# Attention octets re-cut: four heads over 512 queries instead of eight heads over 256

### Which function is being tuned?

```python
x = x + attn(ada_ln(x) @ Wq + bq, kv0) @ Wp + bp                                  # layer 0, 77 keys
x = x + g_msa * (attn(rope(q(x)), rope(k(x)), v(x), mask) @ attn_out_W)            # layer 1, self
x = x + g_x * (attn(ln_mod(x) @ cq_W, cond_tokens @ ck_W, cond_tokens @ cv_W) @ co_W)  # 77 keys
x = x + g_mlp * (gelu(ln_mod(x) @ mlp_W1 + mlp_b1) @ mlp_W2 + mlp_b2)

def attn(q, k, v, mask):
    s = einsum('bqhd,bkhd->bhqk', q, k) * HD ** -0.5    # masked keys get a very low score
    return einsum('bhqk,bkhd->bqhd', softmax(s), v)
```

### Which lines change?

An octet becomes four heads, one side of one width half, over all 512 queries of the half. Matmuls of scores, picks and products have 512 columns instead of 256, and there are half as many of them. The maximum passes go by width half first and by half of the queries second. The parts of the maximum are turned by width half: each turn now transposes four tiles of 128 instead of two, and its copy is 512 wide. The normalised heads are gathered for two octets, and one 512 wide transpose closes them. The projection of a slot's first 256 queries needs all four octets, so it moves from place 5 of its slot to place 1 of the next.

```diff
-            weights_e = area(19456, 4096).rearrange("p (n i s q) -> p n i s q", n=2, i=GROUPS, s=2)
+            weights_e = area(19456, 4096).rearrange("p (n i q) -> p n i q", n=2, i=GROUPS)
             out_t = area(23552, 1024).rearrange("p (n s) -> p n s", n=2)
...
-            out_s = area(24576, 512).rearrange("p (n s) -> p n s", n=2)
+            out_s = area(24576, 512)
...
-            parts_1 = area(29184, 256, BF16).rearrange("p (h t v) -> p h t v", h=2, t=2)
+            parts_1 = area(29184, 256, BF16).rearrange("p (t v) -> p t v", t=4)
...
-                    h, m, step = k // 2, k % 2, 4 * self.n + k
+                    m, h, step = k // 2, k % 2, 4 * self.n + k
...
-                    nc.vector.tensor_reduce(peaks[:, self.n % 2, h, :, :, 2 * m:2 * m + 2],
+                    nc.vector.tensor_reduce(peaks[:, self.n % 2, m, :, 2 * h:2 * h + 2, :],
...
-                def parts(self, pool, h):
-                    whole = peaks[:, self.n % 2, h]
-                    high, middle, low = (parts_1[:, h].rearrange("p t (i v) -> p i t v", i=GROUPS)
-                                         [:, :, :, 4 * j:4 * j + 4] for j in range(N_PART))
-                    mp0 = 4 * (2 * self.n + h)
-                    pool.wait_ge(max_taken.sem, 4 * self.n + 2 * h + 2)
+                def parts(self, pool, m):
+                    whole = peaks[:, self.n % 2, m]
+                    high, middle, low = (parts_1.rearrange("p t (i v) -> p i t v", i=GROUPS)
+                                         [:, :, :, 4 * j + 2 * m:4 * j + 2 * m + 2] for j in range(N_PART))
+                    mp0 = 4 * (2 * self.n + m)
+                    pool.wait_ge(max_taken.sem, 4 * self.n + 2 * m + 2)
...
                 def scores(self, pe, o):
-                    h, m = o // 2, o % 2
-                    cols = slice(h * Q, (h + 1) * Q)
-                    if m == 0:
-                        wait_evicted(pe, self.turns[h])
+                    m, side = o // 2, o % 2
+                    if side == 0:
+                        wait_evicted(pe, self.turns[m])
                     octet = 4 * self.n + o
                     if octet + 2 < 4 * N:
                         pe.wait_ge(max_taken.sem, octet + 3)
                     else:
                         pe.wait_ge(exp_done.sem, 2 * octet)
                     if self.own:
-                        at = self.u * HALF + h * Q
                         for i in range(GROUPS):
-                            nc.tensor.matmul(ps[:, i, :], ident_bf[:],
-                                             mask_one[:, at:at + Q].rearrange("p (o q) -> p o q", o=1)
-                                             .to_broadcast([P, 2, Q]), start=True, stop=False)
-                    for s in range(2):
-                        for i in range(GROUPS):
-                            rows = slice(32 * i, 32 * i + 32)
-                            nc.tensor.matmul(ps[0:self.keys, i, s * Q:(s + 1) * Q], self.key_rows(rows, m)[:, s, :],
-                                             self.q[rows, m, cols], start=not self.own, stop=False)
-                        for i in range(GROUPS):
-                            rows = slice(32 * i, 32 * i + 32)
-                            last = nc.tensor.matmul(ps[0:self.keys, i, s * Q:(s + 1) * Q],
-                                                    pick_max[rows, 2 * m + s, 0:self.keys], rows_1[rows, self.n % 2, cols],
-                                                    start=False, stop=s == 1 or not self.own)
+                            nc.tensor.matmul(ps[:, i, :], ident_bf[:], mask_one[:, self.u * HALF:(self.u + 1) * HALF],
+                                             start=True, stop=False)
+                    for i in range(GROUPS):
+                        rows = slice(32 * i, 32 * i + 32)
+                        nc.tensor.matmul(ps[0:self.keys, i, :], self.key_rows(rows, m)[:, side, :], self.q[rows, m, :],
+                                         start=not self.own, stop=False)
+                    for i in range(GROUPS):
+                        rows = slice(32 * i, 32 * i + 32)
+                        last = nc.tensor.matmul(ps[0:self.keys, i, :], pick_max[rows, o, 0:self.keys],
+                                                rows_1[rows, m, :], start=False, stop=True)
...
-                    for s in range(2):
-                        for j in range(GROUPS):
-                            last = nc.tensor.matmul(ps[32 * j:32 * j + 32, 4 + o % 2, s * Q:(s + 1) * Q],
-                                                    self.value(8 * m + 2 * j + s), weights_e[0:self.keys, o % 2, j, s, :],
-                                                    start=True, stop=True, skip_group_check=True)
+                    for j in range(GROUPS):
+                        last = nc.tensor.matmul(ps[32 * j:32 * j + 32, 4 + o % 2, :], self.value(8 * m + 2 * j + side),
+                                                weights_e[0:self.keys, o % 2, j, :], start=True, stop=True,
+                                                skip_group_check=True)
                     last.then_inc(pv_done.sem, 1)
 
                 def normalise(self, dve, o):
-                    h, m, at = o // 2, o % 2, 4 * self.n + o
-                    of = out_t[:, o % 2].rearrange("p (s k w d) -> p s k w d", s=2, w=2, d=HD)
-                    inv = inverses[:, o % 2].rearrange("p s (k o) -> p s k o", o=1)
+                    m, side, at = o // 2, o % 2, 4 * self.n + o
+                    of = out_t[:, o % 2].rearrange("p (k w d) -> p k w d", w=2, d=HD)
+                    inv = inverses[:, o % 2].rearrange("p (k o) -> p k o", o=1)
                     dve.wait_ge(pv_done.sem, at + 1)
                     nc.vector.transpose(out_t[:, o % 2], ps[:, 4 + o % 2, :]).then_inc(out_read.sem, 1)
                     dve.wait_ge(out_read.sem, at + 1)
-                    nc.vector.reciprocal(inv, of[:, :, :, 1, 0:1]).then_inc(inverted.sem, 1)
+                    nc.vector.reciprocal(inv, of[:, :, 1, 0:1]).then_inc(inverted.sem, 1)
                     dve.wait_ge(inverted.sem, at + 1)
-                    nc.vector.tensor_tensor(out_s[:, o % 2].rearrange("p (k s d) -> p s k d", s=2, d=HD),
-                                            of[:, :, :, 0, :], inv.to_broadcast([P, 2, Q // 32, HD]), ALU.mult)\
+                    if side == 0 and at >= 2:
+                        dve.wait_ge(normed.sem, at // 2)
+                    nc.vector.tensor_tensor(out_s.rearrange("p (k s d) -> p k s d", s=2, d=HD)[:, :, side, :],
+                                            of[:, :, 0, :], inv.to_broadcast([P, HALF // 32, HD]), ALU.mult)\
                         .then_inc(scaled_ready.sem, 1)
-                    dve.wait_ge(scaled_ready.sem, at + 1)
-                    nc.vector.transpose(heads_out[:, self.n % 2, m, h * Q:(h + 1) * Q], out_s[:, o % 2])\
-                        .then_inc(normed.sem, 1)
+                    if side:
+                        dve.wait_ge(scaled_ready.sem, at + 1)
+                        nc.vector.transpose(heads_out[:, self.n % 2, m, :], out_s).then_inc(normed.sem, 1)
...
             class MaxTurn(Piece):
-                def __init__(self, of, h):
-                    self.of, self.h = of, h
+                def __init__(self, of, m):
+                    self.of, self.m = of, m
 
                 def pe(self, pe):
                     self.unit = take()
-                    pe.wait_ge(max_part.sem, 4 * (2 * self.of.n + self.h) + 4)
+                    pe.wait_ge(max_part.sem, 4 * (2 * self.of.n + self.m) + 4)
                     wait_free(pe, self.unit)
-                    for t in range(2):
+                    for t in range(4):
                         last = nc.tensor.transpose(bank_of(self.unit).bitcast(BF16)[:, t * P:(t + 1) * P],
-                                                   parts_1[:, self.h, t, :], ident_bf[:])
+                                                   parts_1[:, t, :], ident_bf[:])
                     last.then_inc(filled[self.unit[0]].sem, 1)
 
                 def act(self, act):
                     wait_full(act, self.unit)
-                    nc.scalar.activation(rows_1[:, self.of.n % 2, self.h * Q:(self.h + 1) * Q],
-                                         bank_of(self.unit).bitcast(BF16)[:, 0:Q], ACT.Copy)\
+                    nc.scalar.activation(rows_1[:, self.m, :], bank_of(self.unit).bitcast(BF16)[:, 0:HALF], ACT.Copy)\
                         .then_inc(evicted[self.unit[0]].sem, 1)
 
             class Project(Piece):
@@ -1638,7 +1633,7 @@
 
                 def pe(self, pe):
                     of, self.unit = self.of, take()
-                    pe.wait_ge(normed.sem, 4 * of.n + 2 * self.k + 2)
+                    pe.wait_ge(normed.sem, 2 * of.n + 2)
...
                 n = slot_of[b, u, layer]
-                put(n, 5, attends[n].outs[0])
+                put(n + 1, 1 if n + 1 < N else 0, attends[n].outs[0])
```

(16 more changed lines are left out.)

### Where does the old version spend its time?

How to read it: one execution, slowest core, us unless ns; L and a number is a source line. 1 busy time by engine, 2 the same in 40 slices (tenths; PEclk the granted TensorE clock), 3 DMA queues, 4 the chain that set the end, 5 groups by cost and what they waited for, 6 DMA issues and landing times.

```text
span 1126.1 us, 18594 instructions
## 1 busy us (share of the span) xinstructions
PE 924.6 (82%) x7770; PEld 551.5 (49%) x7771; DVE 586.2 (52%) x1210; ACT 418.3 (37%) x517; POOL 144.6 (13%) x268
## 2 busy tenths in 40 slices
PE   0673368887878898999989899999999899998887
PEld 0642134544434454556456545564555455655555
DVE  0137346775546776555547766744654556552110
ACT  0000124432223432641762357616723467362211
POOL 1000311210101121111111211100120011010010
PEclk9997569998899998999999999999999999999989
DMA  8500000000000000001000100000000000000000
GB/s 295 197 0 0 3 1 1 1 2 1 1 1 2 1 1 1 1 1 38 1 1 1 38 2 1 1 19 1 2 1 20 1 1 2 1 20 1 19 19 19
DMA packets 14812, 20.34 MB, mean 18 GB/s; under 512 B 664, under 2 KB 13058, under 8 KB 14466
## 3 DMA queue, kind: packets, MB, share of 16 engines
q1 hardware_dynamic: 14722, 19.08, 5.0%
HBM read 14.88 MB, written 4.19 MB: 17 GB/s over the span
## 4 chain that ended last, share of the span: by engine, by line
PE 68%; DVE 12%; ACT 6%; issue 3%; POOL 0%; DVEq 0%
PE ps L1924 10%; PE ps L1903 9%; PE ps L1566 9%; PE ps L1649 7%; PE ps L1595 7%; PE ps L1768 7%; PE ps L1520 7%; DVE neg_max L1528 6%; PE ps L1515 3%; ACT arena L1580 3%; PE ps L1560 3%; PE ps L1570 2%; PE ps L1741 2%; ACT arena L1750 1%; DVE tile_max L1685 1%
## 5 line engine op out<-in xcount | busy, mean ns | idle before, releaser
L1528 DVE TENSOR_REDUCE neg_max<-ps 128x16 f32<-128x1232 f32 (+1 forms) x96 | 165.1, 1720 | 97.2 <-PE ps L1520 96.5
L1580 ACT ACTIVATE arena<-ps 77x1024 f32<-77x1024 f32 (+1 forms) x128 | 123.9, 1018 | 196.7 <-PE ps L1570 196.6
L1605 DVE STREAM_TRANSPOSE arena<-ps 128x512 f32<-128x512 f32 x96 | 68.7, 715 | 197.5 <-PE ps L1595 197.5
L1903 PE MATMUL ps<-arena,w 128*128 128x512 f32 x256 | 126.0, 625 | 11.9 <-ACT arena L1750 9.6
L1924 PE MATMUL ps<-w_gated,arena 128*128 128x256 f32 x512 | 116.1, 383 | 9.4 <-DVE w_gated L1888 5.0
L1924 PEld LDWEIGHTS ps<-w_gated,arena 128*128 128x128 f32 x512 | 95.6, 190 | 30.7 <-DVE w_gated L1888 8.4
L1566 PE MATMUL ps<-arena,k_ctx_all 32*77 32x256 f32 x1024 | 81.6, 405 | 27.5 <-DVE neg_max L1528 27.3
L1750 ACT ACTIVATE arena<-ps,affine 128x512 f32<-128x512 f32 x64 | 46.3, 773 | 153.6 <-PE ps L1741 153.6
L1580 ACT ACTIVATE arena<-ps,key_bias 77x1024 f32<-77x1024 f32 x64 | 67.6, 1105 | 90.0 <-PE ps L1570 89.9
L1903 PEld LDWEIGHTS ps<-arena,w 128*128 128x128 f32 x256 | 46.8, 196 | 63.6 <-issue 47.9
L1909 ACT ACTIVATE arena<-ps,vec 128x512 f32<-128x512 f32 x64 | 44.0, 687 | 76.7 <-PE ps L1903 76.4
(11 more groups left out here) (162 smaller groups left out, 1310.9 us busy)
## 6 DMA issues: line engine op xcount, KB each, us to landing
out<-arena SPq DMA_DIRECT2D x8, 512.0 KB, 2.9
arena<-in_x SPq DMA_DIRECT2D x3, 1024.0 KB, 12.7
arena<-in_adaLN_W SPq DMA_DIRECT2D x1, 2304.0 KB
w<-in_mlp_W SPq DMA_DIRECT2D x2, 1024.0 KB, 11.4
arena<-in_mask SPq DMA_DIRECT2D x1, 1024.0 KB, 14.7
arena<-in_x SPq DMA_DIRECT2D x2, 512.0 KB, 3.7
w_qkv<-in_qkv_W SPq DMA_DIRECT2D x1, 768.0 KB, 8.8
const<-in_shape_consts SPq DMA_DIRECT2D x1, 587.5 KB
```

The costliest lines, as they stand in the source:

```text
L1528: nc.vector.tensor_reduce(peaks[:, self.n % 2, h, :, :, 2 * m:2 * m + 2], ps[:, 0:GROUPS, 0:4 * self.keys].rearrange("p i (t s k) -> p i t ...
L1580: nc.scalar.activation(weights_e[0:self.keys, o % 2, 2 * pair:2 * pair + 2] .rearrange("p i s q -> p (i s q)"), ps[0:self.keys, 2 * pair:2 ...
L1605: nc.vector.transpose(out_t[:, o % 2], ps[:, 4 + o % 2, :]).then_inc(out_read.sem, 1)
L1903: last = nc.tensor.matmul(bank_of(self.unit), w_1[:, c, self.f * P:(self.f + 1) * P], xT_mlp[:, c, :], start=(c == 0), stop=(c == C - 1))
```

### How fast was the old version?

| | before |
|---|---|
| median of 3 runs | 1127.83 us (1127.69 to 1128.72) |
| profiled execution: its own time | 1127.82 us |
| profiled execution: span of the core | 1126.1 us |
| granted TensorE clock, mean | 0.949 |
| TensorE busy with matmuls | 924.6 us (82%), 7770 instructions |
| TensorE weight loads | 551.5 us (49%), overlapping |
| VectorE busy | 586.2 us (52%) |
| ScalarE busy | 418.3 us (37%) |
| GpSimd busy | 144.6 us (13%) |

### Did it help?

Slower: a run takes 1.4% more time than it did.

The changed kernel takes 1143.78 us (median; 1143.24 to 1144.59) against 1127.76 us before: the ratio is 1.0142, with a 95% interval of 1.0124 to 1.0160. It is slower by 16 us. The profiled execution took 1144.28 us, its span is 1142.5 us, its mean granted TensorE clock 0.940 (before 0.949).

The account below looks back on a forecast made before the run. The prediction took TensorE to bound the kernel where the change acts. Minus 19 us for gaps, plus 5 for transposes, plus 3 for a wait made about minus 11 us: 1117 us, range 1103 to 1129.

Parts of the forecast that it names:

- The saving of 19 us: Scores, picks and products on TensorE: fewer gaps between short matmuls save 0.20 us per octet, 19 us over 96 octets.
- The turns of the maximum: On TensorE, the maximum's turns transpose 96 tiles more, at about 0.05 us each, costing 5 us more.
- The wait of a slot's first projection for all heads: Behind the next slot's first maximum pass: up to 2.3 us for VectorE, mostly hidden, 3 us on all slots together.
- a later normalisation at every slot boundary: VectorE reductions and evictions delay it over half a microsecond more at each slot boundary; near 1134 us; chance slower 0.14.

### Why was the prediction wrong?

The forecast was 1117 us, 11 us faster, and the kernel took 1143.8 us against 1127.8, 16 us slower. The main cause of the miss is that the forecast saving did not exist, about 1 us instead of 19; the main cause of the slowdown is that TensorE ran more of its time at half clock, which is worth 7 to 10 of the 16 us. Executions of one kernel differ by their mean granted clock, by 1.05 us for 0.001 of it (ten executions of one variant lay on that line from 1126.3 to 1139.5 us); "at equal clock" below means brought to a mean clock of 0.950 with that slope.

**The saving of 19 us was the step that failed.** The prediction took the pace of full matmuls, 0.228 us for 256 columns, found that an octet took 0.20 us longer than its columns at that pace, and put the rest on gaps between short matmuls, which halving their number would remove. Measured, the scores and picks of an octet went from 1.252 to 1.244 us and its products from 1.003 to 0.998 us (medians at full clock): 0.013 us an octet, about 1.2 us in 96 octets instead of 19. So nearly all of the excess belongs to the group as a whole, not to each matmul; what makes it stays open. The pace itself was taken from 256 column matmuls, so it already held the gap of each. The trace of the kernel before could have priced that gap: matmuls of full width that follow each other at full clock start 216 ns apart with 256 columns and 429 ns with 512 (medians), so one long one saves 3 ns against two short ones. The Trainium skill's page "TensorE: Matmul & The Clock Gate", section "Back-to-back issue gap", gives the isolated gap beyond the columns as 2.5 ns per matmul. An estimate from it alone would have been 0.03 us for 12 matmuls less in the scores, or 0.008 us if four that run at once count as one; the trace agrees with the second, with 0.008 us. A chain of kernels that put the change together in steps bears it out: the kernel with the projection moved, four transposes a turn, the wait for all heads and the wider copy, but narrow octets, took 1132.9 us at equal clock, the changed one 1134.9: 2.0 us more, not 19 less.

**The turns of the maximum were sized right as work, and their effect was not.** Their 96 more transposes were put at 5 us, and they are busy for 5.7 us. Four transposes instead of two, alone, cost 2.5 us at equal clock, 1.6 us on top of the moved projection, because the rest hides in waits (2.2 us less idle in its trace). But they also lowered the clock: with this edit alone the kernel took 1136.7 us, 9 to 10 us more than before.

**The wait of a slot's first projection for all heads was sized about right, 3 us against 2.4, but placed wrongly.** It was expected at the slot boundaries. It is paid once, after the last octet, where no other piece stands before the projection: 2.33 us in the changed kernel.

**What the prediction left out is the place that the move empties, and the clock.** It asked only what the projection waits for at its new place. In slots without MLP work the old place then holds nothing, and TensorE waits for VectorE's maximum: 2.97 us near 200 us, where before it waited 1.38 us, for the heads. From that wait on the granted clock was half for 10 us, and four matmuls that took 1.94 us took 3.73. The same fall came with 256 column octets when only the projection was moved, and it went away in the changed kernel when eight matmuls on constants filled the place. Over all eight profiled kernels the five with the place empty fall between 199 and 203 us, and the three with it filled do not. That shows the empty place as the cause of this fall. It is not the cause of all: four transposes a turn with nothing moved lowered the mean clock from 0.951 to 0.944 too. Both edits together, with narrow octets, bring it to 0.941 and the time to 1139.2 us: the whole fall of the clock, and 12 of the 16 us. All variants ran at 0.941 to 0.947 on average, the kernel before at 0.951. The Trainium skill's page "TensorE: Matmul & The Clock Gate", section "A second HAM failure mode: psum-queue depth-cycling", tells of a kernel whose frequent short idles between matmul groups let the clock swing; the traces here agree that it swings without a long pause, with 34 us at half clock between 171 and 449 us even before, where no wait is longer than 2.51 us. Five of the six falls there began during a wait of 2.4 to 2.5 us or within 1.5 us after it, and two such waits passed without a fall. What makes one schedule of short waits fall more often than another stays open.

**The sum as measured.** At a clock of 0.950 the move is worth -0.4 us, the turns on top +1.6, the wait +2.4, the wider copy +1.4, the wide octets with their normalisation +2.0: together +7.0 (1134.9 against 1127.9). The fall of the mean clock from 0.9507 to 0.9415 is worth 9.7 us at 1.05 us for 0.001, and 7 us at the slope of 0.78 that the kernel before shows; the small items then take the difference. With that slope the small items are larger too, 9.5 us together. By the trace alone, the split is 10 us by the clock, 5 us more idle and 1 us more work. The prediction gave slower a chance of 0.14, with a time of 1134 us, by a later normalisation at every slot boundary. That this is near the 1134.9 us at equal clock is luck: that wait is paid once.

### What carries over to other kernels?

Time a group of matmuls against the same columns in another cut before calling the rest "gaps": if the rest is paid once for a group, fewer instructions in it save next to nothing. When a piece is moved, look at the place that it leaves as well as the one that it gets, above all where it was the only work between a wait and its end. And compare variants of a TensorE bound kernel at equal granted clock: here ten executions of one kernel differed by 13 us, on a line with their clock, more than most of the effects. Count its matmuls as well: records that a trace lacks read as idle time.

### What did the runs show of the hardware that was not expected?

Adding work can cost more than itself. Two more bf16 transposes in each of 48 turns are 5.5 us of work, and the kernel took 9 to 10 us longer, as its mean clock went from 0.951 to 0.944. And adding about 19 us of work in ten idle places cost nothing (1143.0 us against 1143.8): by the traces idle time fell by 13 us and the clock's loss by 4, with the mean clock at 0.947 instead of 0.9415.

Four row groups of fp32 matmuls with 256 columns and with 512 columns stream at nearly the same rate at full clock, 1.252 and 1.244 us for an octet's scores and picks, and at half clock too: 2.36 us with 256 columns (203.63 to 205.99 in the kernel with the projection moved) and 2.35 us with 512 (201.82 to 204.17 in the changed one).
